# Expert rows scattered straight into the output of a decoder layer

**Profiler page.** One profiled execution on the slowest core, in us unless ns is written; L12 is line 12 of the kernel. 1 busy time (PEld: TensorE's weight loads), 2 busy tenths in 40 slices (PEclk: granted clock), 3 DMA queues, 4 the chain that ended last, 5 costly groups with the idle time before them and its releaser, 6 DMA issues. The chain is left out here.

```text
span 1613.6 us, 30463 instructions
## 1 busy us (share of the span) xinstructions
PE 1443.5 (89%) x9786; PEld 1005.9 (62%) x9787; DVE 926.1 (57%) x2169; ACT 794.3 (49%) x1625; POOL 667.0 (41%) x708
## 2 busy tenths in 40 slices
PE   3799999999959999779999999999728999999994
PEld 2455665556438888655655555565316888888883
DVE  3677667776627777557787777777332333333331
ACT  1266556665625555416566566556403444444441
POOL 4244444454212333345466665764321322333231
PEclk9899999999979999879999999999858999999997
DMA  7533333233122543533333443444582333333334
GB/s 136 154 92 95 98 101 102 80 96 100 42 76 92 167 162 116 174 100 118 98 116 119 130 127 107 130 133 163 202 294 44 50 52 50 53 50 52 50 53 121
DMA packets 175510, 173.32 MB, mean 107 GB/s; under 512 B 47777, under 2 KB 159777, under 8 KB 174241
## 3 DMA queue, kind: packets, MB, share of 16 engines
q1 hardware_dynamic: 151168, 133.09, 27.7%
q0 software_dynamic: 13296, 18.00, 6.8%
q10 hardware_dynamic: 10928, 20.73, 3.8%
HBM read 105.73 MB, written 70.20 MB: 109 GB/s over the span
## 5 line engine op out<-in xcount | busy, mean ns | idle before, releaser
L985 DVE TENSOR_REDUCE self_maxes<-self_row 128x1 f32<-128x384 f32 (+3 forms) x352 | 213.9, 637 | 97.1 <-PE self_row L501 95.7
L985 DVE TENSOR_REDUCE ffn_maxes<-ffn_row 128x1 f32<-128x384 f32 (+3 forms) x352 | 216.1, 635 | 88.0 <-PE ffn_row L501 86.9
L673 ACT ACTIVATE self_probs<-self_key 128x512 f32<-128x512 f32 (+1 forms) x352 | 185.6, 558 | 96.4 <-PE self_key L513 92.9
L673 ACT ACTIVATE ffn_probs<-ffn_key 128x512 f32<-128x512 f32 (+1 forms) x352 | 186.1, 558 | 94.2 <-PE ffn_key L513 90.8
L1675 POOL DMA_INDIRECT result_rows<-y_sb,expert_meta x71 | 114.9, 1618 | 278.2 <-DVE y_sb L1767 248.6
L1102 POOL TENSOR_SCALAR_AFFINE_SELECT self_probs<-self_probs 128x512 f32<-128x512 f32 x128 | 80.5, 635 | 162.2 <-ACT self_probs L673 162.1
L498 PE MATMUL self_row<-k_rows,self_q_rows 96*128 96x384 bf16 (+3 forms) x512 | 130.8, 308 | 17.1 <-DMA k_rows<-self_parts 12.9
L498 PE MATMUL ffn_row<-k_rows,ffn_q_rows 96*128 96x384 bf16 (+3 forms) x512 | 131.2, 308 | 15.7 <-DVE ffn_maxes L985 9.2
L1733 ACT ACTIVATE y_sb<-expert_ht 128x512 f32<-128x512 f32 x71 | 42.4, 597 | 203.1 <-PE expert_ht L1696 203.1
L1722 PE MATMUL expert_out<-x_sb,y_sb 128*128 x568 | 134.4, 379 | 0.8 <-ACT y_sb L1733 0.8
L513 PE MATMUL ffn_key<-ffn_q_rows,k_rows 98*128 98x256 bf16 (+3 forms) x512 | 127.6, 302 | 6.2 <-DMA ffn_q_rows<-ffn_max 4.6
(11 more groups left out here) (319 smaller groups left out, 3352.0 us busy)
## 6 DMA issues: line engine op xcount, KB each, us to landing
split_weights<-y_sb SPq DMA_DIRECT2D x64, 256.0 KB, 2.6
hidden_w<-split_weights ACTq DMA_DIRECT2D x8, 2048.0 KB
self_q_rows<-self_parts SPq DMA_DIRECT2D x192, 64.0 KB, 2.3
k_rows<-self_parts SPq DMA_DIRECT2D x192, 64.0 KB, 2.2
ffn_q_rows<-ffn_parts SPq DMA_DIRECT2D x192, 64.0 KB, 2.3
k_rows<-ffn_parts SPq DMA_DIRECT2D x192, 64.0 KB, 2.3
y_sb<-sorted_rows SPq DMA_DIRECT2D x71, 128.0 KB, 2.1
y_sb<-in_L_ffn_w_dram SPq DMA_DIRECT2D x32, 256.0 KB, 3.3
```

The source lines that it names most:

```text
L673: act.activation(probs[g % 2][:, at:at + len(heads) * n], key_ps[(u + g) % 2][:, 0:len(heads) * n], ACT.Exp, scale=DK ** -0.5).then_inc(ex ...
L985: dve.tensor_reduce(maxes[g % 2][:, heads[0]:heads[-1] + 1, qt], row_ps[step % ROW_BANKS][:, 0:len(heads) * n].rearrange("p (h n) -> p h n ...
```

**Starting point.**

| | before |
|---|---|
| time, median of 3 runs | 1613.92 us (1611.98 to 1614.93) |
| profiled execution: its own time / its span | 1615.29 / 1613.6 us |
| PE busy | 1443.5 us (89%) |
| DVE busy | 926.1 us (57%) |
| ACT busy | 794.3 us (49%) |
| POOL busy | 667.0 us (41%) |
| DMA moved | 173.32 MB, mean 107 GB/s |
| scatters of expert results (L1675) | x71, 114.9 us of POOL, 1618 ns each |
| loads of sorted rows | x71, 128 KB each, 2.1 us to landing |

**Computes.**

```python
h = layernorm(x, ln1_scale, ln1_shift)
x = x + attention(h, wq, wk, wv, wo, bo)
h = layernorm(x, ln2_scale, ln2_shift)
# moe_ff(h):
scores = xf @ gate_w
topk_scores, topk_idx = jax.lax.top_k(scores, TOPK)          # TOPK = 2
topk_probs = jax.nn.softmax(topk_scores, axis=-1)
weight = jnp.sum(jax.nn.one_hot(topk_idx, EXPERTS) * topk_probs[..., None], axis=1)
h = silu(einsum('td,edh->eth', xf, w1)) * einsum('td,edh->eth', xf, w2)
out_e = einsum('eth,ehd->etd', h, w3)
out = einsum('etd,te->td', out_e, weight)
return x + out
```

**Patch.** The residual rows and the scatters go into the output itself, seen as 4096 rows. The output has no rows for pads, so the scatter gets a bound: a row whose place is beyond 4095 is left out, without an error. The scratch tensor, the store of 128 rows of zeros behind it, and the copy at the end are gone.

```diff
--- before.py
+++ after.py
@@ -477,9 +477,8 @@
                 if not first:
                     sp.wait_ge(pads_made, 2)
                     sp.dma_start(sorted_dram[PAD_TILE:PAD_TILE + P, :], pad_row).then_inc(pads_out, 16)
-                    sp.dma_start(out_dram[NT * P:(NT + 1) * P, :], pad_row[:, 0:D]).then_inc(pads_out, 16)
                     write_pads(sp, range(0, E_N // 2))
-                    sp.wait_ge(pads_out, (2 + E_N) * 16)
+                    sp.wait_ge(pads_out, (1 + E_N) * 16)
 
                 for mg in range(NG):
                     sp.wait_ge(max_in[mg], 16 * NSEQ)
@@ -1571,7 +1570,7 @@
         tiles_upto=keep("tiles_upto", [P, E_N]), **{"in": ctx.enter_context(nc.semaphore("expert_in"))})
 
 
-def expert_phase(nc, mem, consts, y_sb, w3, route, sorted_dram, result_dram, out_dram):
+def expert_phase(nc, mem, consts, y_sb, w3, route, sorted_dram, out_rows):
 
 
 
@@ -1607,15 +1606,6 @@
             sem(n) for n in ("turned", "rows_t_done", "a_done", "b_done", "silu_done", "hidden_done"))
         ht_full, ht_done, out_full, result_done = (sem(n) for n in ("ht_full", "ht_done", "out_full", "result_done"))
         stored = [sem(f"stored{i}") for i in range(2)]
-        copied_out = [sem(f"copied_out{i}") for i in range(2)]
-
-        def copy_out(eng, half):
-
-            eng.wait_ge(stored[0], (MT // 2 + 1) * 16)
-            eng.wait_ge(stored[1], MT // 2 * 16)
-            for c in range(half * NSEQ // 2, (half + 1) * NSEQ // 2):
-                eng.dma_start(out_dram[c], result_dram[c * SEQ:(c + 1) * SEQ, :]).then_inc(copied_out[half], 16)
-            eng.wait_ge(copied_out[half], NSEQ // 2 * 16)
 
         def each_tile(eng, first, emit):
 
@@ -1662,7 +1652,6 @@
                 load(0, 0)
                 load(1, 1)
                 each_tile(sp, 0, tile)
-                copy_out(sp, 0)
 
             @block.gpsimd
             def _(pool):
@@ -1672,8 +1661,9 @@
 
                     wait(pool, stored[1 - k], (j - k) * 8 + (16 if k else 0))
                     wait_apart(pool, meta_in[m], (j - m) * 4 + 16, passed)
-                    pool.indirect_dma_start(out=result_dram, out_offset=bass.IndirectOffsetOnAxis(ap=meta[m][:, 0:1].bitcast(U32), axis=0),
-                                            in_=result[k], in_offset=None, compute_op=ALU.add).then_inc(stored[k], 16)
+                    pool.indirect_dma_start(out=out_rows, out_offset=bass.IndirectOffsetOnAxis(ap=meta[m][:, 0:1].bitcast(U32), axis=0),
+                                            in_=result[k], in_offset=None, bounds_check=NT * P - 1, oob_is_err=False,
+                                            compute_op=ALU.add).then_inc(stored[k], 16)
 
                 each_tile(pool, 0, scatter)
                 pool.wait_ge(stored[0], (MT // 2 + 1) * 16)
@@ -1744,7 +1734,6 @@
                         act.activation(silu[1 - k], a_ps[1 - k][:], ACT.Silu).then_inc(silu_done, 1)
 
                 each_tile(act, -2, step)
-                copy_out(act, 1)
 
             @block.vector
             def _(dve):
@@ -1783,7 +1772,7 @@
         route["hidden"] = nc.alloc_sbuf_tensor_at("hidden_w", [P, E_N, 2, 2, KC, HID], F32R, offset=early.start)
         sorted_dram = nc.dram_tensor("sorted_rows", (PAD_TILE + P, ROW), F32).ap()
         split_dram = nc.dram_tensor("split_weights", (E_N, P, 2, 2, KC, HID), F32).ap()
-        result_dram = nc.dram_tensor("result_rows", ((NT + 1) * P, D), F32).ap()
+        out_rows = out_dram.rearrange("b t d -> (b t) d")
         route["sorted_dram"], route["split_dram"] = sorted_dram, split_dram
         k_rows = [late.take(f"k_rows{g}", [MROWS, HG, SEQ], BF16) for g in range(NG)]
         values = [late.take(f"values{i}", [P, TT, H, VCOLS]) for i in range(2)]
@@ -1793,9 +1782,9 @@
             wq="Wq", wk="Wk", wv="Wv", bq="bq", bk="bk", bv="bv").items()}, a["ctx_1024"], past_sems, (a["L0_ffn_w1"], a["L0_ffn_w2"]), split_dram)
         attention_phase(nc, early, rest, consts, x_sb, k_rows, values, "ffn", {n: a["L0_ffn_" + m] for n, m in dict(
             wq="wq", wk="wk", wv="wv", wo="wo", bo="bo", ln_scale="ln1_scale", ln_shift="ln1_shift", ln2_scale="ln2_scale", ln2_shift="ln2_shift",
-            gate_w="gate_w", w3="w3").items()}, y_sb=y_sb, out_dram=result_dram, route=route)
+            gate_w="gate_w", w3="w3").items()}, y_sb=y_sb, out_dram=out_rows, route=route)
         w3 = x_sb[:].rearrange("p (e c) d -> p e c d", e=E_N)
-        expert_phase(nc, rest, consts, y_sb, w3, route, sorted_dram, result_dram, out_dram)
+        expert_phase(nc, rest, consts, y_sb, w3, route, sorted_dram, out_rows)
 
 
 # ---- launch: one core; inputs and outputs as the reference has them ----
```

**Effect.** New time over old: 0.992, so faster.

The kernel after takes 1600.61 us, median of 4 runs (1599.54 to 1601.58); before, with one run more, 1614.43 us. The ratio is 0.992, with a 95% interval of 0.9904 to 0.9936. The change is faster, by 13.8 us of the medians. The interval stands for a gain of 10.3 to 15.5 us.

The account below looks back on a forecast made before the run. The prediction took the closing copy alone to set the kernel's end: 1613.9 - 16.3 (copy) + 0.3 (closing wait) - 0.5 (scatters of pads) + 0.2 (bound) = 1597.6 us, range 1594 to 1601.

Parts of the forecast that it names:

- the scatters of pads: Last two scatters, behind the experts: writing nothing, they may land sooner, up to 2 us; 0.5 us counted, without a row.
- the removed copy: End of the kernel, behind the last scatter: the copy of the result rows goes, all on the path, minus 16.3 us.
- the bound: Each of 71 scatters: may cost about 0.6 us before slowing the experts, only the last two show it; 0.2 us counted.
- a few tenths for the closing wait: Behind the last scatter's landing, said to end the kernel: plus 0.3 us.
- the rival of the forecast: Expert loop: bound lengthens scatters by 0.9 us, chain takes 5.5 us a tile, about 1619 us; chance of slower 0.05.
- Residual rows straight into the output: Residual rows' store: the same transfers to another address, off the path, 0 us.

**Why the gain was right in kind and too large.**

The forecast was a gain of 16.3 us and 1597.6 us; measured were 13.8 us and 1600.6 us, just inside the upper edge of the range (1601). A gain of 16.3 us lies outside the measured interval of 10.3 to 15.5 us, so the shortfall is more than noise. That the time fell inside the range was in part luck: a second miss, the scatters of pads, went the other way by 1.6 us, and without it the kernel would have taken about 1602 us. The main cause of the measured gain is the removed copy of 4096 rows from the scratch tensor to the output, 16.3 us in which no engine computed. The kernel gets 3.4 us less than that from it, because GpSimd's closing drain of 3.44 us had run under the copy and is now exposed. With the copy alone left out, and neither bound nor scatter into the output, the stretch from the first scatter to the end fell by 12.8 us (381.46 to 368.62), 12.0 of them behind the start of the last scatter, and the drain of 3.44 us began behind the last landing there as well. The whole change took 13.4 us off that stretch (381.46 to 368.08).

Point by point, from the traces before and after:

| part of the time | before, us | after, us | difference | forecast |
|---|---|---|---|---|
| start of the span to the first scatter | 1232.14 | 1231.72 | -0.4 | 0 |
| first scatter to the last but one | 356.90 | 358.01 | +1.1 | +0.2 (the bound) |
| last but one to the last, and its landing | 4.59 + 3.72 | 3.52 + 2.70 | -2.1 | -0.5 (pads) |
| last landing to the end | 16.26 | 3.84 | -12.4 | -16.0 |

- **The step that failed** is the 0.3 us that the forecast put behind the last landing, as "a few tenths for the closing wait". It took the last landing for the end of the kernel; 3.84 us follow it. The 0.3 us had been guessed from no row, while the trace before already held the number: on the line of the block, GpSimd's drain of 3443 ns, starting at 1597.5 us under the copy. What shows that this drain, and not a fixed closing cost, sets the end: with the last two scatters left out, GpSimd's drain ended at 1590.1 us, under the last tile's work, and the span ended at 1591.4 us, 0.3 us behind VectorE's last result; the kernel took 1593.2 us.
- **The copy's size was right.** The 16.3 us were read rightly; the drain that ran beside the copy was not looked for. Removing the longest of two parallel branches gives no more than the distance to the second.
- **The scatters of pads were counted too low.** Each of the last two lands after 2.7 us instead of 3.7 to 3.8, and each is waited for: 2.1 us, not 0.5. They still make all their packets, so they don't come free. The Trainium skill, "DMA: Bandwidth & Descriptors", section "Anatomy of one DMA — SWDGE (gpsimd) path", says that the fixed cost of a transfer made by GpSimd is mostly waiting for completion, not setup. These traces don't agree for the scatters: the first packet starts 2.1 us after GpSimd's instruction, in both kernels and for pads too, and the landing comes only 0.3 us behind the end of the last packet. What the left-out rows save is the time of the packets between the two, about 1.0 us.
- **The bound costs more than forecast, by an unforeseen way.** It doesn't lengthen GpSimd's part (1557 ns in both), and the scatter before was what GpSimd waited for in 9 of 71 cases, against 8 before; so the rival of the forecast, a chain of scatters that sets the pace and 1619 us, did not happen. Yet the expert loop takes about 1 us longer with it, where 0.2 us was counted: from the first scatter to the 68th all four traces with the bound have 347.9 to 348.1 us, the two without it 346.3 and 347.0. Along with it, TensorE's weight load makes 15 or 16 short stops in place of 7 or 8. The stops are about as long in sum as the difference; why the bound brings them is open.
- **Residual rows straight into the output** were put at nothing, and the traces show no cost: the first scatter stands at 1231.72 us after and 1232.14 before. That start itself moves between traces by up to 8.6 us, far more than this part of the change could.
- The misses add up: +3.6 us (drain), -1.6 (pads), +0.9 (loop) and -0.4 (start of the experts) are 2.5 us, the difference between a gain of 16.3 and one of 13.8 us. The other 0.5 us between 1597.6 and 1600.6 us is the kernel before itself, 1614.4 us with one run more where the forecast had started from 1613.9.

With the bound alone put on the scatters, and the copy kept, the kernel took 1615.73 against 1615.66 us, ratio 1.000 (0.9982 to 1.0018): the 2.0 us that its pads give at the end and the 1.1 us that the loop loses are both below what these times resolve.

**What to carry to other kernels.**

When a last stage is to be removed, don't stop at what it did: list what else ran beside it, engine by engine, down to the closing instructions that the page doesn't count as busy, for the longest of those becomes the new end. GpSimd needed 3.3 to 5.9 us to drain behind its scatters, so give it less to do at the end: here, leaving out two scatters of pads let the drain end under other work, and the kernel took 1593.2 us. That holds only for inputs whose last two tiles are all pads. Or let another engine do the final wait, which gave 0.7 us in one trace. The same drain stands between two stages too, in both kernels: behind the scatters that sort the rows it takes 5.3 us, and no load or computation of the experts starts before it ends (1212.0 us; their first load is issued at 1212.98). No run here tried to shorten that one.

```profile
L399 POOLq DRAIN  x1: 5287/5287/5287, 1206.7 to 1206.7; - x1
```

**What the runs showed of the hardware.**

- GpSimd's drain behind a scatter at the end took 3443 ns in four kernels and 3280 ns in one when the scatter had already landed, and ended 4.1 us behind GpSimd's part of the scatter when GpSimd did not wait for the landing (one trace). Behind the 64 scatters of the attention block it took 5287 ns in all six. Where no scatter stood ahead of it, it took 0.1 to 1.4 us. What sets its length is not shown. At the end VectorE's took 0.5 us, SyncE's 0.007 to 0.12 us.
- Rows that the bound leaves out still make a packet, of 8 bytes in place of 1024: 13296 packets before and after, with 0.91 MB less. A scatter in which all rows are left out still takes 2.7 us to land, against 3.8: 2.1 us to its first packet, and 0.3 us behind its last.
- With the bound the expert loop takes 1.0 to 1.8 us more in 358 (four traces against two), with twice as many 0.2 us stops in TensorE's weight loads. The cause is open.
